# GNN kernel: the first stage's sum by source node, from adding scatters into tables to a sorted table read back by lots

## The diff under test

Each message gets a row of its own in one HBM table of 66,200 rows of 132 floats (528 bytes: the message, its source node within its block, padding), so nothing is added on the way. The table has five lots (groups 0 to 7, to 47, to 79, to 95, to 103, in an interleaved order) and in each lot 25 areas, one for each block of 125 source nodes. The place of a message is counted: once for four groups, TensorE spreads the block numbers over 100 partitions, VectorE compares and takes a running sum, and small matmuls add what came before and turn the result. SyncE zeroes the rows of each area beyond the number that is surely filled. ScalarE applies the weight as it copies the message. When a lot has been written, it is read back in parts of up to 8 rows for each partition; VectorE (GpSimd for the last lot) compares each row's node with 0 to 124, and TensorE multiplies this one-hot matrix with the rows in f32 and sums them. All 104 groups go this way. If an area overflows or is filled less than assumed, the kernel's existing slow path is taken.

```diff
-SPREAD_GROUPS = 15
-MATCHES = 12
-UNITS_END = 12
 CHUNK = 4
-SIDES = 4
+CLASSES = 13
+BATCH = 4
+ROW = 132
+LOTS = ((1, 114, 2, 100), (5, 120, 8, 672), (4, 112, 7, 528), (2, 112, 4, 240), (1, 114, 2, 100))
+RING = 6
+RING_ROWS = 8
+PICKS = 2
+ROUND = 1.5 * 2 ** 23
...
+    ORDER = [c + CLASSES * k for c in range(CLASSES) for k in range(G // CLASSES)]
+    PER_CLASS = G // CLASSES
+    NB = G // BATCH
+    BN = BATCH * NBLK
+    assert PER_CLASS * CLASSES == G and PER_CLASS % BATCH == 0 and sum(a for a, _, _, _ in LOTS) == CLASSES
+    LOT_PARTS = [p for _, p, _, _ in LOTS]
+    LOT_ROWS = [r for _, _, r, _ in LOTS]
+    LOT_ROOM = [p * r for _, p, r, _ in LOTS]
+    LOT_LEAST = [least for _, _, _, least in LOTS]
+    LOT_END = [PER_CLASS * sum(a for a, _, _, _ in LOTS[:q + 1]) for q in range(len(LOTS))]
+    LOT_AT = [NBLK * sum(LOT_ROOM[:q]) for q in range(len(LOTS))]
+    PLACES = NBLK * sum(LOT_ROOM)
+    LAST = len(LOTS) - 1
+    def lot_of(n):
+        return next(q for q in range(len(LOTS)) if n < LOT_END[q])
+    CLEARS = []
+    for q in range(len(LOTS)):
+        rows = LOT_ROOM[q] - LOT_LEAST[q]
+        cuts = -(-rows // P)
+        CLEARS.append([(LOT_LEAST[q] + rows * i // cuts, LOT_LEAST[q] + rows * (i + 1) // cuts)
+                       for i in range(cuts)])
+    UNITS = [(q, c, ch[i:i + RING_ROWS // LOT_ROWS[q]]) for q in range(len(LOTS)) for c, ch in enumerate(CHUNKS)
+             for i in range(0, len(ch), RING_ROWS // LOT_ROWS[q])]
+    FIRST_OF = [min(u for u in range(len(UNITS)) if UNITS[u][0] == q) for q in range(len(LOTS))] + [len(UNITS)]
+    SPANS = ((16, 24), (56, 84), (88, 108), (108, 114))
+    STEPS = SPANS[-1][1] + 2
+    UNIT_STEP = [SPANS[q][0] + (u - FIRST_OF[q]) * (SPANS[q][1] - SPANS[q][0]) // (FIRST_OF[q + 1] - FIRST_OF[q])
+                 for u, (q, _, _) in enumerate(UNITS) if q < LAST]
+    AHEAD = 4
...
-    side_tables = [nc.dram_tensor(f"side_table{j}", [TABLE_ROWS * P, D], F32, kind="Internal").ap()
-                   for j in range(LANES)]
+    sorted_table = nc.dram_tensor("sorted_table", [PLACES, ROW], F32, kind="Internal").ap()
...
+    def places(q, r0, r1):
+        return bass.AP(sorted_table.tensor, (LOT_AT[q] + r0) * ROW,
+                       [[ROW, r1 - r0], [LOT_ROOM[q] * ROW, NBLK], [1, ROW]])
+    def sorted_rows(q, chunk):
+        return bass.AP(sorted_table.tensor, (LOT_AT[q] + chunk[0] * LOT_ROOM[q]) * ROW,
+                       [[LOT_ROWS[q] * ROW, LOT_PARTS[q]], [LOT_ROOM[q] * ROW, len(chunk)], [1, LOT_ROWS[q] * ROW]])
...
-            def clear_side(j):
-                sp.dma_start(side_tables[j].rearrange("(p a) c -> p (a c)", p=P), zeros) \
-                  .then_inc(side_cleared[j], 16)
-            clear_side(0)
-            clear_side(1)
+            sp.dma_start(h_table[N:N + WINDOW, :], zeros[0:WINDOW, 0, 0:D]).then_inc(pad_cleared, 16)
+            def clear_lot(q):
+                for r0, r1 in CLEARS[q]:
+                    sp.dma_start(places(q, r0, r1), zeros[0:r1 - r0, :, :]).then_inc(cleared[q], 16)
+            clear_lot(0)
...
+            def load_unit(u):
+                q, c, some = UNITS[u]
+                if u == FIRST_OF[q]:
+                    for s in range(SLOTS):
+                        sp.wait_ge(scattered[s], 16 * LANES * len(range(s, LOT_END[q], SLOTS)))
+                    sp.wait_ge(cleared[q], 16 * len(CLEARS[q]))
+                if u >= RING:
+                    sp.wait_ge(unit_summed, u - RING + 1)
+                sp.dma_start(ring[0:LOT_PARTS[q], u % RING, 0:len(some) * LOT_ROWS[q], :]
+                             .rearrange("p (b r) c -> p b (r c)", b=len(some)),
+                             sorted_rows(q, some)).then_inc(ring_loaded[u % RING], 16)
+            for n in range(STEPS + AHEAD):
+                if n < G:
+                    g = ORDER[n]
+                    if n >= SLOTS:
+                        sp.wait_ge(msg_summed, n - SLOTS + 1)
+                    start = sp.value_load(base_row[0:1, g:g + 1], min_val=0, max_val=N - 1)
+                    if n == 0:
+                        sp.wait_ge(h_written, 32 * NCH)
+                        sp.wait_ge(pad_cleared, 16)
+                    sp.dma_start(hwin[:, n % SLOTS, :], h_table[bass.ds(start, WINDOW), :]) \
+                      .then_inc(win_loaded[n % SLOTS], 16)
+                if n in range(2, 2 + LAST):
+                    clear_lot(n - 1)
...
-            for t in (1, 2):
-                sp.wait_ge(scattered[t], 16 * landed_after(t, len(TABLED)))
-            for c, ch in enumerate(CHUNKS):
-                if c >= SIDES:
-                    sp.wait_ge(pairs_done, c - SIDES + 1)
-                for j, t in enumerate(side_tables[1:3]):
-                    sp.dma_start(side_in[:, c % SIDES, j, 0:len(ch), :],
-                                 padded_blocks(t, ch[0], ch[-1] + 1)).then_inc(chunk_loaded[c], 16)
+                for u in units_at(n - AHEAD):
+                    load_unit(u)
+                if n in range(3 * SLOTS, 4 * SLOTS):
+                    if n == 3 * SLOTS:
+                        sp.wait_ge(pad_cleared, 16)
+                        for q in range(len(LOTS)):
+                            sp.wait_ge(cleared[q], 16 * len(CLEARS[q]))
+                    k = n - 3 * SLOTS
+                    load_group(k, edge_attr[k * GROUP:(k + 1) * GROUP, :])
+            for u in range(FIRST_OF[LAST], len(UNITS)):
+                load_unit(u)
...
-            for p, g in enumerate(TABLED):
-                pool.wait_ge(msg_ready, p + 1)
-                pool.wait_ge(idx0_ready, p + 1)
+            for n in range(G):
+                s = n % SLOTS
+                pool.wait_ge(msg_ready, n + 1)
+                pool.wait_ge(places_ready, n // BATCH + 1)
+                if n == 0 or lot_of(n) != lot_of(n - 1):
+                    pool.wait_ge(cleared[lot_of(n)], 16 * len(CLEARS[lot_of(n)]))
                 for j in range(LANES):
-                    t = table_of(g, j)
-                    landed = landed_after(t, p) + sum(table_of(g, b) == t for b in range(j))
-                    if landed == 0:
-                        pool.wait_ge(side_cleared[t], 16)
-                    else:
-                        pool.wait_ge(scattered[t], landed * 16)
-                    pool.sem_inc(scatter_open, 1)
                     nc.gpsimd.indirect_dma_start(
-                        side_tables[t][:, :], bass.IndirectOffsetOnAxis(ap=idx0[:, p % SLOTS, j:j + 1], axis=0),
-                        msg[:, p % SLOTS, j, :], None, compute_op=ALU.add).then_inc(scattered[t], 16)
-            for c, ch in enumerate(CHUNKS):
-                n = len(ch)
-                pool.wait_ge(chunk_loaded[c], 16 * 3)
-                if c >= 2:
-                    pool.wait_ge(x1_done, c - 1)
-                nc.gpsimd.tensor_tensor(pair[:, c % 2, 0:n, :], side_in[0:NP_, c % SIDES, 0, 0:n, :],
-                                        side_in[0:NP_, c % SIDES, 1, 0:n, :], ALU.add).then_inc(pairs_done, 1)
+                        sorted_table[:, :], bass.IndirectOffsetOnAxis(ap=place_t[:, n, j:j + 1], axis=0),
+                        msg[:, s, j, :], None).then_inc(scattered[s], 16)
+            for u in range(FIRST_OF[LAST], len(UNITS)):
+                q, c, some = UNITS[u]
+                t = u % PICKS
+                of, wide = LOT_PARTS[q], len(some) * LOT_ROWS[q]
+                pool.wait_ge(ring_loaded[u % RING], 16 * (u // RING + 1))
+                pool.wait_ge(unit_summed, u - PICKS + 1)
+                for r in range(wide):
+                    made = nc.gpsimd.tensor_scalar(picks[0:of, t, r, :], iota_n[0:of, :],
+                                                   ring[0:of, u % RING, r, D:D + 1], None, ALU.is_equal)
+                made.then_inc(last_picked, 1)
...
-            for n in range(G + 4):
-                if 0 <= n - 2 < G:
-                    g, b = n - 2, n % 2
-                    act.wait_ge(msg_summed, g + 1)
-                    if is_spread(g):
-                        e = SPREADS.index(g)
-                        nc.scalar.copy(parts[:, e * LANES:(e + 1) * LANES, 0, :], ps_b[:, b, :, :]) \
-                          .then_inc(hi_done, 1)
-                    else:
-                        p = TABLED.index(g)
-                        if p >= SLOTS:
-                            act.wait_ge(scatter_open, (p - SLOTS + 2) * LANES)
-                        nc.scalar.copy(msg[:, p % SLOTS, :, :], ps_b[:, b, :, :]).then_inc(msg_ready, 1)
-                if 0 <= n - 1 < G:
-                    g, b = n - 1, (n - 1) % 2
-                    act.wait_ge(mix_summed, g + 1)
-                    if g >= 2:
-                        act.wait_ge(msg_summed, g - 1)
-                    nc.scalar.copy(mix[:, b, :, :], ps_mt[0:WINDOW, b, :].rearrange("d (j e) -> d j e", j=LANES)) \
-                      .then_inc(mix_done, 1)
-                if 0 <= n - 3 < G and is_spread(n - 3):
-                    e = SPREADS.index(n - 3)
```

(222 more changed lines are left out.)

508 lines of the change are left out of this document (184 added, 324 removed).

## What the kernel has to compute

```python
h = relu(layernorm(x))
# step 1: message of edge e goes from node dst[e] to node src[e]
side = segment_sum(edge_weight[:, None] * h[dst], src, 3125)
x = x + (h + 3 * side) / 4
h = relu(layernorm(x))
# step 2
m = h[src] + edge_attr                      # softmax over the edges of each dst, per feature
a = segment_softmax(m, dst)
agg = segment_sum(m * a, dst, 3125)
x = x + relu(agg @ mlp_w.T + mlp_b) * scale + h
```

## The kernel as it stood

| what | value |
|---|---|
| time, median of 3 runs | 1338.17 us (1335.38 to 1339.9) |
| profiled execution: its own time / span | 1333.95 us / 1332.1 us |
| busy: PE / DVE / ACT / POOL | 78% / 64% / 43% / 74% |
| chain that ended last, by engine | PE 42%, POOL 35%, issue 13%, DMA 3%, ACT 3%, DVE 2% |
| granted TensorE clock, mean | 0.913 of full speed |
| HBM | 66.98 MB read, 34.98 MB written |

### Profiler output for the unedited kernel

The page is one execution under the profiler, slowest core; times in us unless marked ns, Lnnn a source line. Parts: engine busy times, 40 slices in busy tenths (PEclk is TensorE's granted clock), DMA queues, the critical chain, the costliest instruction groups (busy, mean ns, idle before and its releaser), DMA issues.

```text
span 1332.1 us, 22008 instructions
## 1 busy us (share of the span) xinstructions
PE 1033.8 (78%) x5958; PEld 721.5 (54%) x5958; DVE 857.6 (64%) x2377; ACT 567.5 (43%) x1462; POOL 984.7 (74%) x813
## 2 busy tenths in 40 slices
PE   2888899999999999996600058778777787877886
PEld 1666655555555555574400036666666666666675
DVE  6454556666666666672340557877877778777884
ACT  3233321111111111121100447777777777777784
POOL 3766678888888888888877377777777777777751
PEclk9999999999999999995555579999999999999897
DMA  9433334444444444445463623333333333333412
GB/s 301 77 35 37 36 38 41 42 41 41 41 42 41 41 41 42 41 42 101 36 122 32 153 76 102 107 108 99 108 106 100 107 101 105 108 99 101 103 49 50
DMA packets 116082, 102.98 MB, mean 77 GB/s; under 512 B 17346, under 2 KB 95140, under 8 KB 115488
## 3 DMA queue, kind: packets, MB, share of 16 engines
q0 software_dynamic: 64576, 50.64, 28.0%
q1 hardware_dynamic: 50608, 50.68, 13.4%
q10 hardware_dynamic: 816, 0.70, 0.2%
HBM read 66.98 MB, written 34.98 MB: 77 GB/s over the span
## 4 chain that ended last, share of the span: by engine, by line
PE 42%; POOL 35%; issue 13%; DMA 3%; ACT 3%; DVE 2%; ACTq 0%; SPq 0%; POOLq 0%; DVEq 0%
POOL msg L660 29%; PE ps_sum L890 19%; PE ps_b L906 10%; PE ps_mt L933 7%; POOL side_table L642 6%; DMA side_table<-msg,idx 2%; PE ps_cap L917 2%; PE ps_cap L918 2%; ACT mix L727 1%; PE ps_mt L928 1%; DMA msg<-h_table,idx_t 0%; PE ps_sum L987 0%; ACT oh L761 0%; DVE stats L1091 0%; DMA side_in<-side_table 0%
## 5 line engine op out<-in xcount | busy, mean ns | idle before, releaser
L642 POOL DMA_INDIRECT side_table<-msg,idx x356 | 558.7, 1570 | 155.8 <-issue 80.6
L660 POOL DMA_INDIRECT msg<-h_table,idx_t x416 | 399.7, 961 | 136.2 <-issue 125.8
L890 PE MATMUL ps_sum<-matches,bank 128*128 128x500 bf16 (+1 forms) x1260 | 259.9, 354 | 0.1
L987 PEld LDWEIGHTS ps_sum<-bank 128*128 128x128 f32 x1664 | 207.5, 196 | 57.1 <-issue 51.9
L987 PE MATMUL ps_sum<-bank 128*128 128x64 f32 x1664 | 202.0, 276 | 2.7 <-DVE bank L1353 2.7
L1189 DVE TENSOR_TENSOR equal<-ps_cap,idx_t 128x512 f32<-128x512 f32 x89 | 61.5, 691 | 207.5 <-PE ps_cap L918 207.5
L906 PE MATMUL ps_b<-hwin,mix 64*128 64x128 f32 x832 | 159.6, 348 | 29.7 <-ACT mix L727 29.7
L906 PEld LDWEIGHTS ps_b<-hwin,mix 64*128 64x128 f32 x832 | 135.3, 244 | 70.2 <-ACT mix L727 48.2
L727 ACT COPY mix<-ps_mt 64x512 f32<-64x512 f32 x104 | 60.1, 578 | 257.1 <-PE ps_mt L933 238.6
L890 PEld LDWEIGHTS ps_sum<-matches,bank 128*128 128x128 bf16 x1260 | 106.4, 98 | 116.0 <-issue 12.0
L721 ACT COPY msg<-ps_b 128x512 f32<-128x512 f32 x89 | 52.1, 585 | 229.3 <-PE ps_b L906 204.2
(11 more groups left out here) (138 smaller groups left out, 1188.6 us busy)
## 6 DMA issues: line engine op xcount, KB each, us to landing
m<-in_edge_attr_dram SPq DMA_DIRECT2D x103, 256.0 KB, 2.7
side_table<-m SPq DMA_DIRECT2D x4, 1664.0 KB, 8.3
msg<-h_table,idx_t POOLq DMA_INDIRECT x416
side_table<-msg,idx POOLq DMA_INDIRECT x356, 3.3
hwin<-h_table SPq DMA_DIRECT2D x104, 32.0 KB, 2.1
side_in<-side_table SPq DMA_DIRECT2D x12, 256.0 KB, 5.0
h_table<-hs SPq DMA_DIRECT2D x12, 224.0 KB
xs<-in_x_dram SPq DMA_DIRECT2D x6, 256.0 KB, 6.1
```

Source lines behind the costliest of these rows:

```text
L642: nc.gpsimd.indirect_dma_start(side_tables[t][:, :], bass.IndirectOffsetOnAxis(ap=idx0[:, p % SLOTS, j:j + 1], axis=0), msg[:, p % SLOTS, ...
L660: nc.gpsimd.indirect_dma_start(gathered[:, g % LANDING, j, :], None, h2_table[:, :], bass.IndirectOffsetOnAxis(ap=rows[:, g, j:j + 1], axi ...
L890: mm = pe.matmul(ps_sum[:, c % 2, 0:cols], parts[:, l, t, :], matches[:, u % MATCHES, 0:cols], start=(l == 0 and t == 0), stop=(l == SLANE ...
L987: mm = pe.matmul(ps_sum[:, b, q * WINDOW:(q + 1) * WINDOW], ec[:, b, q, j, :], oh[:, b, j, :], start=(j == 0), stop=(j == LANES - 1))
```

## Timing with the edit

The kernel now needs 1.6% less time.

The changed kernel takes 1315.72 us (median of four runs, 1310.91 to 1316.5) against 1336.78 us before in the same comparison (1333.78 to 1339.9): a ratio of 0.9835, 95% interval 0.9801 to 0.9869. The profiled execution took 1310.91 us, with a span of 1309.2 us.

What follows compares the result with a forecast made beforehand. GpSimd was to set stage 1's pace up to group 56, TensorE afterwards: 325 us, last group 650, sums 746; less 25, plus 12 for norm and write, gathers near 732, 33 us earlier. Predicted 1305 us, range 1245 to 1370.

Steps and rivals of the forecast that it cites:

- a plain scatter costs what a gather does: Stage 1, GpSimd: 416 plain scatters at 1.27 us make 528 us, against 356 adding ones at 1.88 us, 669 us.
- The forecast's alternative: Stage 1, GpSimd: a plain scatter costs 1.54 us, last scatter at 825 us, time near 1430 us; chance of slower 0.29.
- zeroing 25,200 rows: Start of stage 1, DMA queue: 88 us of zeroing, 77 us between windows of groups 2 and 6; GpSimd loses about 40.
- TensorE reaches step 56: Stage 1: GpSimd leads at 5.1 us a group up to group 56, which TensorE reaches near 325 us.
- The steps behind it: Stage 1 from group 56, TensorE's pace: 28 steps of 6.8 us, 4 of 3.1 and 16 of 7.7 us.
- 0.52 us for an f32 matmul: TensorE in stage 1: four f32 matmuls took 2.07 us, so 575 row matmuls at 0.52 us make 299 us.
- the last group is done at 650 us: Late stage 1: TensorE finishes the last group at 650 us, after its steps from group 56.
- the 185 rows behind it: End of stage 1, TensorE: 185 row matmuls, 96 us, follow the last group, so the sums end at 746 us.
- the gathers start near 732 us: Start of stage 2: first gather near 732 us instead of 764.8, 33 us earlier; layer norm and h2 write take 12 us.
- The 25 us that the forecast took off: Stage 1: windows and clearing may be cheaper by 25 us than the terms given for them.
- The last 50 rows: End of stage 1, TensorE: 50 of the 575 f32 row matmuls come last, at 0.52 us each.
- first term: Stage 1, GpSimd: a plain scatter costs what a gather does, 416 x 1.27 = 528 us, 5.1 us a group.

## Looking back

### Why the prediction was right, and which of its steps missed

**The main cause.** The kernel got faster because a scatter that doesn't add takes GpSimd 0.984 us and one that adds 1.570 us. With only the adding left out of the kernel before (its sums are then wrong) the time was 0.945 of its own and the first gather of the second stage started 66 us earlier. The changed kernel loses 125 us in two places of its own. Moving the zeroing of its table out of the way of the first windows brought it from 0.9835 to 0.9585 of the time before; making VectorE's comparisons one step ahead of the sums that need them brought it to 0.9003; both together brought it to 0.8868, with the first gather at 620.0 us instead of 745.1. What was left without these edits is 19.7 us in the start of the second stage, and 1.65% of the time.

The cheaper scatter is not the whole gain. The kernel before with plain scatters starts its first gather at 698.5 us, the changed kernel with both losses mended at 620.0 us. These 78.5 us come from the rest of the change, and no run divides them. What the traces show is that up to 593 us the kernel before comes no further with plain scatters than with adding ones, with TensorE busy all the time from 200 to 500 us, and that the change takes the bf16 sums (260 us of matmuls) and the matrices of equal sources off TensorE. That these matmuls are where the 78.5 us come from is likely and not shown.

**Forecast: a plain scatter costs what a gather does, 5.1 us for the four of a group.** Right: 984 ns against 956 for the gather, with 0.30 us of issue behind it. The forecast's alternative, that the direction is dear and the time ends near 1430 us, fell with the same row.

**Forecast: zeroing 25,200 rows costs GpSimd about 40 us at the start.** Right in kind and nearly in size. SyncE's queue let windows 3, 4 and 5 go at 41.5, 56.9 and 74.4 us, each behind the zeroing of a lot; moving the zeroing put the first gather 31 us earlier.

**Forecast: TensorE reaches step 56, where the second lot's sums begin, near 325 us, and from there it sets the pace.** Right: the first of these sums began at 327.8 us. The steps behind it were forecast at 6.8 us and took 7.6 (28 steps from 327.8 us to about 541), and this step of the forecast missed. It was a sum of TensorE's work, with 0.52 us for an f32 matmul and nothing for waits. The measured 7.6 us are 6.1 us of everything else and 1.5 us of waiting: 43.3 us, before 19 of the 25 units, for VectorE's comparison of the same unit. And the price was too high. A unit of eight such matmuls, 4.2 us in the forecast, takes 3.75 us where the granted clock is 0.50 and 2.03 us where it is 1.00. The forecast had read it from eight passes of the window product at 84 us in the kernel before, 2.07 us; in the same trace the same eight passes take 1.16 us at 593 us. The missed term is this order of work: VectorE starts the comparison of step n only after it has served step n's spread of the window numbers, and TensorE asks for it in the same step. With that one order changed the 43.3 us became 0.0, the wait in the whole stage fell from 95.9 to 26.3 us (of which 23.5 us are for the reading back of two lots), and the stage became 104 us shorter, while 140 us of matmuls added on TensorE left the time the same (0.9813 against 0.9835). So a price that was too high stood in for a wait that was not seen.

**Forecast: the last group is done at 650 us, the 185 rows behind it end 96 us later at 746 us, and the gathers start near 732 us, 33 us earlier.** The gathers started at 745.05 us, 19.7 us earlier. TensorE had done the last group at about 672 us, 22 us late, and the sums ended at 736.4 us, only 64 us behind it. The forecast took TensorE's 0.52 us for every row; at the clock of 1.00 between 680 and 700 us a row takes it 0.25. The 25 us that the forecast took off for cheaper windows and clearing, without a row to show them, just about made up for that. The last 50 rows were put down to TensorE as well; it was GpSimd that set the end, with comparisons of 0.59 us each, 28.9 us in all:

```profile
704.86 0.74 POOL bank L685 x2
705.60 0.46 issue
706.05 7.42 POOL bank L685 x13
713.48 0.08 issue
713.56 4.54 POOL bank L685 x8
...
732.76 3.61 PE ps_sum L937 x16
736.39 0.70 DVE xs L1258
```

(The changed kernel's chain that ended last, start us, us, what.) So the time of 1315.7 us lies in the range of 1245 to 1370 around 1305, by a right first term and later terms whose errors partly cancel, which is luck: 23 us too little for the steps of the second lot, 32 us too much for the rows at the end, and 25 us taken off without a reason.

**Open.** What the half clock costs the changed kernel is not shown. The granted clock was 0.59 in the mean from 300 to 600 us, before the change it was 1.00 from 200 to 500 us with TensorE busy all the time. With the comparisons ahead it was 0.79 from 300 to 600 us and the same 1150 passes took 174.0 us instead of 220.5, but waits and clock changed together. With the added matmuls it was 0.50 from 200 to 300 us, and TensorE was busy by the profile, in which the ends of matmuls are modelled, for all of that stretch. The Trainium skill, "TensorE: Matmul & The Clock Gate", section "What's actually happening", tells of a gate with two states, 1.2 and 2.4 GHz, which activity opens. The trace agrees on the two rates: 3.75 us at 0.50 and 2.03 us at 1.00 for the same sixteen passes. In the stretch with the added matmuls it does not agree, and there the measurement decides: the clock stayed at its lower level, 0.50, with TensorE's row full.

### What to carry to other kernels

Price an indirect DMA by what it asks for, not by its bytes: giving the rows places of their own, writing them plainly and summing later on TensorE took a third off each scatter here (1.27 us with the issue behind it, for 1.88). When new work is interleaved into an engine's in-order program, look at which step makes each operand and which step asks for it: made in the same step, the comparisons held TensorE for 83 us in all (the 96 us less 12 for reading a lot back), and one step ahead for 3. And housekeeping transfers issued from the queue that also feeds the pipeline belong behind its first loads; here that order was worth 31 us.

### What the runs showed of the hardware that I had not expected

- The adding alone makes GpSimd's part of a scatter of 128 rows of 512 bytes 1.57 us instead of 0.98, and the software queue's transfers dearer as well: 28.0% of the engines' span and 64,576 packets with adding, 12.7% and 24,704 packets without, for the same 50.64 MB. A scatter lands after 3.3 us with adding and after 2.2 us without (medians).
- 354 matmuls of 512 columns (139.9 us busy) could be added on TensorE in a stage that TensorE paces, without a measurable change of the time: they took the place of waits, and the other passes became 38 us shorter.
- Early in the stage the page's clock says 1.00 while passes run at the slow rate: eight passes of the window product took 2.07 us there (at 100 us in the changed kernel), 2.07 us later at 0.50 (at 200 us), and 1.16 us in faster stretches (at 355 us). So here the duration of a known matmul was the surer sign, and the prediction's price came from such an early stretch.
